# A two-block transformer kernel: keys and queries of layer 1 stored and fetched piece by piece, late inputs loaded early, and a new order of work

## The edit

- **Stores and fetches by piece.** `KW` is cut in three: `KA` (two stores, waits for `piece1`), `KB` (two stores, waits for `piece2`), `KW` (one store of the third piece's keys and queries, waits for `piece3`). `QS` is cut in three: `QC` (waits for KA's stores; the first piece's keys and queries into the row blocks that meet a third piece), `QA` (waits for KA's and KB's; the four blocks of first and second pieces), `QS` (waits for KW's; the third pieces). Each has three loads. A slot thus has 5 stores and 9 loads for 6 and 3. The same 6 blocks of rows are filled, in another order.
- **The last slot's parts on VectorE.** `rot`, `r1` and `p3` of slot 3 run on DVE; those of slots 0 to 2 stay on POOL.
- **Late loads early.** The MLP's weights, `rope` and `b2` are issued at the start, behind a wait for the first part of `packB`, before SP's planned order begins. The steps `abs` and `KS` 0 no longer wait for moves X 0 or X 1 in the plan.
- **Zero products.** `WARM_UP` 18 to 15; `KEEP_WARM` 40 to 32, at other rounds (`"Z 1": 1`, `"XT3 0": 9`, none at `A1 1` and `XT3 1`).
- **Planner.** The late `H` steps may not come before the last `exp` is out of its bank; `sp` handoff 39 to 0, `stay` 12 to 24, `pool` 250 to 245, `CHAIN` shorter; all of `BONUS` and `EARLY` replaced, so every engine's order changes.

```diff
-WARM_UP = 18
+WARM_UP = 15
-LATE_LOADS = (1, 1)
+ON_DVE = (PAIRS - 1,)
 KEEP_WARM = {
+    "X 0": 2, "QX 0": 7, "XT3 0": 9, "F 9": 4, "Z 1": 1, "V1 0": 6, "A1 3": 2, "QX 2": 1,
 }
...
+    if kind == "part" and a[0] in ("rot", "r1", "p3"):
+        return ((("dve", 480) if a[1] in ON_DVE else ("pool", 1000)),)
...
-        return out + [moved("QS", c)]
+        return out + [moved(name, c) for name in ("QC", "QA", "QS")]
...
             sp.dma_start(xr[:, :, :], xr_d.rearrange("(t p) d -> p t d", p=P)).then_inc(in_xr, 16)
+            sp.wait_ge(in_B, 16)
+            sp.dma_start(packB[:, late:], packB_d[:, late:]).then_inc(in_W, 16)
+            sp.dma_start(rope[:, :, :, :], rope_d).then_inc(in_rope, 16)
+            sp.dma_start(b2[:, :], b2_d.rearrange("(a n) -> a n", a=1).to_broadcast([P, D])).then_inc(in_b2, 16)
...
+                elif name in ("KA", "KB"):
+                    k = ("KA", "KB").index(name)
+                    sp.wait_ge((piece1, piece2)[k], arg + 1)
+                    sp.dma_start(keys_d[:, 2 * k:2 * k + 2], k3.to_broadcast([P, 2, PAIR])).then_inc(kq_out[k][arg], 16)
+                    sp.dma_start(own_d[:, k:JOINT:2], q3.to_broadcast([P, 2, P])).then_inc(kq_out[k][arg], 16)
                 elif name == "KW":
                     sp.wait_ge(piece3, arg + 1)
...
+                    sp.dma_start(last1_d[arg], kq3[:, arg % 2, 2, :]).then_inc(kq_out[2][arg], 16)
+                elif name == "QA":
+                    sp.wait_ge(kq_out[0][arg], 32)
+                    sp.wait_ge(kq_out[1][arg], 32)
...
-                            pe.wait_ge(qk_in[c], 16 * 3)
+                            pe.wait_ge(qk_in[c], 16 * 9)
```

More of the change, by code:

```diff
@@ L248, in needs_of @@
     p = lambda name, arg=0: (("part", name, arg), 0)
-    moved = lambda name, arg: (("move", name, arg), DMA_TIME)
+    moved = lambda name, arg: (("move", name, arg), DMA_TIME + (1000 if name == "QA" else 0))
     if kind in ("exp", "values", "max"):
@@ L271, in needs_of @@
         out = [(("late", a[0] - LATE_RING), 0)] if a[0] >= LATE_RING else []
-        return out + ([r("XT3", MLP_SLOTS[-1]), p("ternary", (0, 3)), (("max", NM - 1), 0)] if what == "H" else [p("act", FK - 1), p("ternary", (1, 3))])
+        return out + ([r("XT3", MLP_SLOTS[-1]), p("ternary", (0, 3)), (("max", NM - 1), 0), (("freed", NE - 1), 0)] if what == "H" else [p("act", FK - 1), p("ternary", (1, 3))])
     if kind == "take_end":
@@ L286, in needs_of @@
             return [r("Q", arg[0])]
[L287 removed]
+        return [{"out": lambda: p("norm4", arg), "KA": lambda: p("p1", arg), "KB": lambda: p("p2", arg), "KW": lambda: p("p3", arg), "QC": lambda: moved("KA", arg),
+                 "QA": lambda: moved("KB", arg), "QS": lambda: moved("KW", arg)}.get(name, lambda: r(name, arg))()]
     if name == "split":
@@ L336, in engine_orders @@
     chains += [[("move", "Q", (g, j)) for j in range(REP)] for g in range(KV0)]
-    chains += [[("move", "KW", s), ("move", "QS", s)] for s in range(PAIRS)] + [[("move", "out", s)] for s in range(PAIRS)]
+    chains += [x for s in range(PAIRS) for x in ([("move", name, s) for name in ("KA", "KB", "KW", "QS")], [("move", "QC", s)], [("move", "QA", s)])]
+    chains += [[("move", "out", s)] for s in range(PAIRS)]
     chains += [[(("take", G), ("part", "scale", G) if G < NG0 else ("round", "F", G))[k] for G in range(len(GROUPS)) for k in range(2)]]
@@ L452 @@
 BONUS = {
[4 rows of a table removed]
-    "QD": 81500, "QS": -3000, "exp": 1500, "act": 46500, "max": 0, "late": 41000, "take_end": 328000, "FE": 103500,
[6 rows of a table added]
 }
 EARLY = {
[32 rows of a table removed]
[30 rows of a table added]
 }
@@ L1107, in _ @@
                     if s >= 2:
-                        act.wait_ge(kq_out[s - 2], 16 * 6)
+                        for k in range(PIECES):
+                            act.wait_ge(kq_out[k][s - 2], 16 if k == 2 else 32)
                     act.activation(kq3[:, s % 2, 0, :], krot[:, :], ACT.Copy).then_inc(piece1, 1)
@@ L1432, in part @@
                     normalise("O", arg, x4[:, arg:arg + 1, :], r2[:, arg:arg + 1, :], 1).then_inc(out_ready[arg], 1)
+                elif name in ("rot", "r1", "p3"):
+                    combine(dve, name, arg)
                 elif name == "rhs":
```

97 lines of the change are left out of this document (47 added, 50 removed), and 72 rows, old and new, of tables (BONUS, EARLY).

## What the kernel has to compute

```python
Q = _rope(Q, freqs); K = _rope(K, freqs)
scores = jnp.einsum('bhqd,bhkd->bhqk', Q, K) / sqrt(d)
probs = jax.nn.softmax(jnp.where(causal, -jnp.inf, scores), axis=-1)
heads = jnp.einsum('bhqk,bhkd->bhqd', probs, V)
```

## Baseline

| | us |
|---|---|
| median of 3 runs | 229.56 (229.31 to 232.57) |
| the profiled execution | 230.57 |
| its slowest core, first to last instruction (core 5) | 228.6 |
| its fastest core (core 6) | 221.6 |

### Its profile

The page is one execution under the profiler, slowest core; times in us unless marked ns, Lnnn a source line. Parts: engine busy times, 40 slices in busy tenths (PEclk is TensorE's granted clock), DMA queues, the critical chain, the costliest instruction groups (busy, mean ns, idle before and its releaser), DMA issues.

```text
span 228.6 us, 6811 instructions; the slowest of 8 cores (221.6 to 228.6 us)
## 1 busy us (share of the span) xinstructions
PE 206.1 (90%) x2574; PEld 125.7 (55%) x2574; DVE 169.0 (74%) x571; ACT 128.2 (56%) x262; POOL 84.5 (37%) x139
## 2 busy tenths in 40 slices
PE   7997896799899999999999988999869999999882
PEld 3564653466556455674574445657535556565571
DVE  0398789369999889799879948999830599952362
ACT  2332457155647456565568344864727865789830
POOL 8800123029769506634317014421651110112151
PEclk9999999799999999999999999999997999999997
DMA  6970029313000000136150350000036000000001
GB/s 157 245 103 8 1 72 271 88 47 93 6 1 0 4 3 1 47 84 161 31 101 5 107 106 2 3 4 3 0 92 120 4 6 1 5 6 0 3 11 34
DMA packets 18287, 11.63 MB, mean 51 GB/s; under 512 B 7877, under 2 KB 17349, under 8 KB 18117
## 3 DMA queue, kind: packets, MB, share of 16 engines
q1 hardware_dynamic: 18192, 11.04, 20.5%
q0 software_dynamic: 64, 0.18, 0.5%
HBM read 6.90 MB, written 2.62 MB: 42 GB/s over the span
## 4 chain that ended last, share of the span: by engine, by line
PE 68%; DVE 13%; issue 8%; ACT 5%; DMA 3%; SPq 1%; POOLq 0%; POOL 0%; ACTq 0%; DVEq 0%
PE ps_acc L896 15%; PE ps_s L904 11%; PE ps_st L981 8%; DVE scratch L1467 5%; PE ps_acc L889 4%; PE ps_s L907 4%; PE ps_st L907 3%; ACT probs L1020 3%; PE ps_st L904 2%; PE ps_st L913 2%; PE ps_pt L924 2%; PE ps_pt L839 2%; PE ps_pt L783 2%; DMA QZ<-mrow_b 2%; DMA queries<-mrow 2%
## 5 line engine op out<-in xcount | busy, mean ns | idle before, releaser
L1020 ACT ACTIVATE probs<-ps_st 128x512 f32<-128x512 f32 x152 | 85.1, 596 | 43.8 <-PE ps_st L981 27.0
L1467 DVE CUSTOM_DVE_ANT_0 scratch<-ps_s,causal 128x256 bf16<-128x256 f32 (+3 forms) x128 | 63.6, 516 | 5.9 <-PE ps_s L904 3.9
L1470 DVE TENSOR_REDUCE mx<-ps_s 128x1 f32<-128x512 f32 x64 | 43.8, 685 | 16.1 <-PE ps_s L907 10.1
L1160 POOL TENSOR_SCALAR_AFFINE_SELECT probs<-probs 128x512 f32<-128x512 f32 (+1 forms) x40 | 21.8, 547 | 83.9 <-ACT probs L1020 82.9
L904 PE MATMUL ps_s<-KT,queries 96*128 96x512 f32 (+2 forms) x96 | 33.7, 412 | 3.1 <-DVE mx L1467 3.1
L981 PE MATMUL ps_st<-queries,KT 98*128 98x512 f32 x72 | 28.7, 445 | 1.1 <-DMA queries<-mrow 1.1
L904 PEld LDWEIGHTS ps_s<-KT,queries 96*128 96x128 f32 x96 | 17.1, 191 | 11.7 <-DVE mx L1467 5.6
L896 PE MATMUL ps_acc<-probs,V 128*32 128x256 f32 (+1 forms) x320 | 22.8, 376 | 0.6 <-ACT probs L1020 0.6
L889 PE MATMUL ps_acc<-probs,V 128*9 128x128 f32 x576 | 22.3, 276 | 0.0
L896 PE MATMUL ps_acc<-probs,ones 128*32 128x256 f32 (+1 forms) x320 | 22.1, 368 | 0.0
L907 PE MATMUL ps_st<-QZ,KF 103*32 103x256 bf16 x440 | 20.9, 277 | 0.4
(11 more groups left out here) (170 smaller groups left out, 310.9 us busy)
## 6 DMA issues: line engine op xcount, KB each, us to landing
queries<-QHL SPq DMA_DIRECT2D x24, 64.0 KB, 2.3
KF<-keys SPq DMA_DIRECT2D x4, 384.0 KB, 4.2
rope<-rope_in SPq DMA_DIRECT2D x1, 1024.0 KB, 9.2
packB<-packB_in SPq DMA_DIRECT2D x1, 963.0 KB, 9.0
keys<-kq SPq DMA_DIRECT2D x4, 192.0 KB, 2.2
QZ<-own SPq DMA_DIRECT2D x8, 96.0 KB, 4.4
xT<-xT_in SPq DMA_DIRECT2D x2, 256.0 KB, 5.5
xr<-xr_in SPq DMA_DIRECT2D x1, 512.0 KB, 13.8
```

The source lines that it names most:

```text
L1020: act.activation(probs[:, e % PROBS_RING, :], ps_st[e % ST_RING][:, :], ACT.Exp, scale=SCALE[GROUPS[E_STEPS[e][0]][0]]).then_inc(st_free, 1)
L1160: return pool.affine_select(out=view, in_=view, compare_op=ALU.is_ge, fill=0.0, base=0, pattern=[[0, heads], [1, P]], channel_multiplier=-1)
L1467: dve.tensor_tensor_reduce(out=scratch[:, m % 2, 0:w], in0=src, in1=(causal0, causal1)[l][:, 512 - w:512], scale=1.0, scalar=LOWEST, op0=A ...
L1470: dve.reduce_max(dst, src, axis=AX.X).then_inc(s_free, 1)
```

## A guess before measuring

The prediction took waits and half clock on the slowest core, 6.3 us that another core lacks, as what a change can remove. Terms summed to -7.2 us, from the median of 229.56 to 222.4 us; range 218.0 to 229.0.

## On the chip

Change in run time: -2.3%.

| | before | after |
|---|---|---|
| median, same chip (us) | 229.59 (229.31 to 232.57, 4 runs) | 223.88 (223.56 to 238.2, 4 runs) |
| ratio, 95% interval | | 0.9765 (0.9732 to 0.9799) |
| profiled execution | 230.57 | 224.14 |
| spans of the cores | 221.6 to 228.6 | 220.5 to 222.4 |

The account below looks back on a forecast made before the run.

Parts of the forecast that it names:

- -0.5: Other zero products: 4 fewer at 0.24 us each, half of it in waits that stay; -0.5 us, bounds 0 and -1.0.
- Late loads, -3.5 and +0.5 at X 0: Wait at 38 us and half clock behind it go, -3.5 us; move X 0 lands later behind `rope`, +0.5 us.
- Slot 3's chain, -4.5: Slot 3's first maximum comes 7.5 us earlier, at 172.0 us, of which 4.5 us become time; bounds 0 and -7.5.
- rival B: Slower: QC, QA and QS wait at SP's head for stores, delaying row moves and exponentials; 237 us, chance 0.07.
- Slot 2, -1.7: Slot 2's chain gains by the same cut, on POOL; its PE wait of 1.67 us goes; bounds 0 and -3.1.
- Three operations on DVE, +0.6: Slot 3's three parts moved from POOL add work to busy DVE, ahead of maxima; +0.6 us, bounds -0.5 and +3.
- SP +0.5: Five more issues per slot on SP, 10 us of issue time, among rows exponentials need; +0.5 us, bounds 0 and +4.
- the end +0.5: Four late H products now come behind the last exponentials; +0.5 us, bounds -1 and +2.
- The new order, +0.9: Seams between steps everywhere else can be better or worse; no row prices it; +0.9 us, bounds -2 and +3.
- A: PE and DVE swallow slot 3's gain; only the early wait and half of slot 2's count; 226.3 us, chance 0.17.
- D: SP reaches KA only behind X 10 or slot 3's tail stays late; gap at 169 stays; 227.1 us, chance 0.11.
- C: More than forecast: both clock falls gone and the chain at its lower bound; 216.7 us, chance 0.09.

Follow-up runs that it names:

- the plan from the old tables: Changed kernel's moves, loads and VectorE parts, with planner tables, KEEP_WARM and WARM_UP of the kernel before, order planned from them: 232.61 us, ratio 1.0152.
- KW 3 first: Changed kernel with one move in SP's order, KW 3 ahead of QA 3: 223.50 us, ratio 0.9755.
- the re-planned kernel: Changed kernel with KW 3's priority raised by 100000 and all orders planned anew: 224.88 us, ratio 0.9804.

## Looking back

### Why the prediction was right, and where it was not

**The whole.** 222.4 us forecast, 223.9 measured, inside the range. The reason given first carried the result: the slowest core has waits and half clock that another core lacks. The clock's falls before the last exponential are gone on every core, PE has no wait over 2 us at 38, the spans lie within 1.9 us, and the query moves land in 2.1 us (DMA issues of the page):

```profile
queries<-QHL SPq DMA_DIRECT2D x24, 64.0 KB, 2.1
rope<-rope_in SPq DMA_DIRECT2D x1, 1024.0 KB, 11.0
```

Two signs failed: DVE's wait for slot 3 and the time from rotary product to first maximum, both below. As sums, the terms ahead of that wait (-3.5, +0.5, -1.7) are -4.7 where the slowest cores show -4.2, and the terms behind it (-4.5, +0.6, +0.5) are -3.4 where they show -2.0; the other three (-0.5, +0.5, +0.9) belong to no one place. So the place of the gain was right, and its cause at slot 3 was not.

**Late loads, -3.5 and +0.5 at X 0.** Measured alone: -2.7 us (-1.5 to -3.8 by the interval of its ratio), or -1.2 by the medians of all runs. `rope` lands at 23.7 us, as forecast (23 to 27). X 0 is issued at 21.27 on core 7 (20.95 before on core 5), and its rows, 3.53 us of the chain that ended last before, are no longer in it, so the +0.5 does not show.

**Slot 3's chain, -4.5: this step failed.** It forecast 12 us from rotary product to first maximum and DVE waiting under 4; the chain took 18.5 and DVE waits 8.5. Three parts of the working were wrong for the new order: `rot` right behind the rotary product (it waits 2.5 us in DVE's stream), SP never waiting and free of X 10 (its three DMAs stand ahead), and landings of 1.6 us for the third piece's store (4.5 us in SP's queue and 3.7 to land on core 7). The durations taken were right: 0.55 us for each part on DVE, 0.52 on ACT. The deeper error is to put PE's gap from 168 to 171 and the fall behind it down to this chain. They belong to X 10's rows, the 3.82 us above; rival B names this in passing (the six stores "already delay the rows of X 10 now"), and the late third load fits it, but the working of the term did not use it. And a shorter chain is not time by itself: the plan from the old tables has it at 13.2 us, near enough to 12, and is slower than before; KW 3 first takes little from the time, and the re-planned kernel nothing. Behind the start of DVE's wait the slowest cores differ by 2.0 us, and that includes the half clock and four zero products fewer. The price of the stores in the new order, 4 us, has the same reason as the gap: with whole stores X 10's rows are 3.7 us late, and PE has waits and falls to the lower clock. That it is near the 6.2 of this term and slot 2's together is luck.

**Slot 2, -1.7.** PE has no wait over 0.7 us left there and DVE none over 1.2, on any core between 112 and 152 us. The early loads alone made this chain late on five cores, which suggests that the two parts of the change need each other. The term was not measured by itself.

**Three operations on DVE, +0.6.** About 0: 0.2% the other way, inside the intervals. The effect of a blocked VectorE is small but seen: in the plan from the old tables POOL's masking ran from 157.44 to 158.07, and `rot`, started at 157.68, took 0.80 us on core 4 (0.80 to 0.82 on all eight), where in the changed kernel it takes 0.55 with POOL idle. That goes the way of the rule quoted in the prediction, at 0.25 us and not the 1.0 of the worst case. POOL in the timeline of core 4:

```profile
157.44 0.63 POOL L1191 TENSOR_SCALAR_AFFINE_SELECT probs<-probs 128x512 f32<-128x512 f32 x1 [0.29 <-ACT probs L1050]
```

And DVE:

```profile
157.68 0.80 DVE L699 TENSOR_TENSOR krot<-packA 128x384 f32<-128x384 f32 x1
```

**SP +0.5, the end +0.5.** Neither shows as time. The tail grew by 1.2 us, and moving the H products back gives the same total. SP's queue does bite inside slot 3's chain, where PE waits 1.0 to 1.5 us for it on the odd cores and not at all on the even ones.

**The new order, +0.9: not measured.** No run has the new mechanism in the old order. The plan from the old tables is about 9 us slower than the changed kernel (1.0152 and 0.9765), far outside the bounds of -2 and +3. That shows what the order can be worth once the mechanism changes: a plan that takes away PE's work beside slot 3's chain and puts X 10 last loses more than the moves and loads win. It does not say what the changed kernel's order gains or costs against that of before, so whether +0.9 was right in size or sign stays open. The sum came out within 1.5 us with the chain's cause wrong and this term untested, which is in part luck.

**The rivals.** A said that PE swallows slot 3's gain. For DVE's wait this is what happened; its 226.3 is 2.4 too high, and what makes up the 2.4 is not shown. D is right that DVE's gap stays and that X 10 is in front, though only of QA and what follows: KA and KB are issued ahead of it. Its price of 227.1 is 3.2 too high. B did not occur, and C's clock came true without its chain.

### What to carry to other kernels

Compare a fast core with the slowest before pricing a wait: the fast core here had an 8.7 us wait of DVE too, so it could not be worth much, and what differed (a gap at 38 us and what followed from it) was most of the gain. Before a gap of PE is put down to a long chain beside it, read what ends it: here it was three small row loads on the same queue. When a chain is shortened, look up which engine is full beside it, and ask whether the written order has anything else to give that engine; if not, its gap only moves. A plan made anew from old tables is a new order and has to be compared step by step with the old one before its time is read. Remove zero products when their wait goes, as they stand in front of the work behind them.

### What the runs showed of the hardware that was not expected

- A 96 KB store on SP's queue, issued behind 480 KB of loads (QA's and QC's), lands in 3.7 to 3.9 us on the odd cores and 2.0 to 2.5 on the even ones, and in 1.9 us on all eight when issued ahead of them.
- A 4 KB row load with six stores issued right behind it lands in 3.3 to 3.8 us on five of eight cores, where its neighbours take 1.7, and the second store takes 1.4 to 1.9 us to issue there instead of 0.5.
- The lower clock for 3.4 to 6.8 us on all cores, with nine zero products saved, cost under 1 us where ACT had room; 18 zero products at two gaps won 1.2% where PE was alone on the path.
- Two runs of one instruction differ by 0.25 us (0.80 for 0.55) on all eight cores, in the plan where POOL's masking overlaps it by 0.39 us.
